# Attention and routed experts on one core: opening without moved copies, expert down product in full fp32, route weights spread by transfer, closing in halves

## What was changed

- The Python-level loop is unrolled, and the first step becomes an opening of its own for each engine. The first sequence's scores are made from query and key parts where they lie (three products of 32 rows, hi x hi, hi x lo, lo x hi), with two pairs of banks in turn; the second sequence's norm, queries and keys are made there too. Some matmuls on constants are put in between (`keep_clock`).
- The weights of the experts come in two halves on their own semaphores, the second half behind the first sequence's values; turning them is split over the opening and the first step with pairs.
- Down projection: one fp32 product in place of three fp32r ones. High and low parts of hidden are gone.
- Route weights go to DRAM and come back spread over 64 partitions by two transfers a pair, into a ring of 8; GpSimd multiplies by them (DVE did). The product with the selector is gone.
- Up has two banks in turn; gate of pairs 5 and 7 has banks of its own; x2's parts have two buffers; the residual x has its own buffer; the norm x2 is made on ACT. The lag from gate to down is 5 slots instead of 3.
- The closing norm of a sequence is moved behind the pairs of its step and into the next; the last sequence closes in two halves of tokens.

```diff
-    LAG = 3
+    OPENING_STAGES = [(hf, gp) for hf in range(2) for gp in range(HG // 2)]
+    GB, HB = 6, 4
+    LAG = 5
+    RING = 8
+    AHEAD = 2
+    AT_ONCE = 3
     EARLY, LATE = range(PAIRS // 2), range(-PAIRS // 2, 0)
     GU_TURNS, DOWN_TURNS = PAIRS // 2, PAIRS // 4
...
+        def gate_bank(e, p):
+
+            if e == LAST:
+                return gate_ps[:]
+            return {5: work_a[:], 7: score_ps[:, 0]}.get(p, gate_ps[:])
+
+        def value_banks(a):
+
+            return ((gate_ps[:], up_even[:]), (work_a[:], work_b[:]))[a] if a < 2 else (score_ps[:, 0], score_ps[:, 1])
+
+        def score_banks(s, u):
+
+            return (up_odd[:], y_ps[:]) if s == 0 and u % 2 else (score_ps[:, 0], score_ps[:, 1])
+
+        def run_steps(opening, step):
+            opening()
             step(1, 0, None, 0)
-            with eng.Fori(2, NSEQ) as a:
+            for a in range(2, NSEQ):
                 step(a, a - 1, a - 2, a - 1)
             step(None, NSEQ - 1, NSEQ - 2, NSEQ - 1)
             step(None, None, NSEQ - 1, None)
...
+            def store_route(b):
+
+                sp.wait_ge(route_t_ready, b + 1)
+                for r in range(RING):
+                    at_least(sp, route_in[r], 32 * (PAIRS // RING) * b)
+                sp.dma_start(route_dram, route_t[:]).then_inc(route_out, 16)
+                sp.wait_ge(route_out, 16 * (b + 1))
+
+            def spread_route(e, p):
+
+                n = e * PAIRS + p
+                rows = route_dram.rearrange("(p e) t -> e p t", e=2)
+                at_least(sp, hidden_ready, n + 1 - RING)
+                for half in range(2):
+                    sp.dma_start(route_wide[INNER * half:INNER * (half + 1), n % RING, :],
+                                 rows[half, p:p + 1].partition_broadcast(INNER)).then_inc(route_in[n % RING], 16)
...
+            def weigh(e, p):
                 n = e * PAIRS + p
-                pool.wait_ge(h_hi_ready, n + 1)
+                pool.wait_ge(route_in[n % RING], 32 * (n // RING + 1))
+                pool.wait_ge(gated_ready, n + 1)
                 at_least(pool, down_done, n + 1 - HB)
-                pool.tensor_tensor(h_lo[:, p % HB, :], hidden[:, p % 2, :], h_hi[:, p % HB, :].bitcast(F32),
-                                   ALU.subtract).then_inc(h_lo_ready, 1)
+                pool.tensor_tensor(hidden[:, p % HB, :], gated[:, n % GB, :], route_wide[:, n % RING, :],
+                                   ALU.mult).then_inc(hidden_ready, 1)
...
-            def hidden_high(e, p):
-                n = e * PAIRS + p
-                act.wait_ge(hidden_ready, n + 1)
-                at_least(act, down_done, n + 1 - HB)
...
                 n = e * PAIRS + p
                 dve.wait_ge(silu_ready, n + 1)
                 dve.wait_ge(up_done, n + 1)
-                dve.tensor_tensor(gated[:, p % 2, :], silu_sb[:, p % 2, :], up_ps[:], ALU.mult).then_inc(gated_ready, 1)
-
-            def weigh(e, p):
-                n = e * PAIRS + p
-                dve.wait_ge(gated_ready, n + 1)
-                dve.wait_ge(route_wide, n + 1)
-                at_least(dve, h_lo_ready, n - 1)
-                dve.tensor_tensor(hidden[:, p % 2, :], gated[:, p % 2, :], route_ps[:],
-                                  ALU.mult).then_inc(hidden_ready, 1)
...
+                        dve.tensor_scalar(y_var[:, js], y_moments[:, js, 1], EPS, None, ALU.add).then_inc(y_moments_ready, 1)
+                    for j in range(TILES):
+                        last = dve.tensor_scalar(ffn[:, j, :], ffn[:, j, :], y_moments[:, j, 0:1], None, ALU.subtract)
+                    ordered(last)
+                    dve.wait_ge(x1_less_ready, 1)
+                    for half in range(2):
+                        dve.wait_ge(y_rstd_ready, e + 1 + half)
+                        for j in range(half * HT, (half + 1) * HT):
+                            dve.scalar_tensor_tensor(out=res[:, j, :], in0=ffn[:, j, :], scalar=y_rstd[:, j:j + 1],
+                                                     in1=x1_less[:, j, :], op0=ALU.mult, op1=ALU.add).then_inc(res_ready, 1)
+                    return
+                ordered(dve.tensor_tensor(ffn, turned_y, zero_part(e), ALU.add))
+                dve.sem_inc(work_b_free, 1)
+
...
+            def own_queries_in_place():
+
+                for low in range(2):
+                    if low:
+                        dve.wait_ge(q_lo_ready, 1)
+                    else:
+                        dve.wait_ge(first_hi, 1)
+                    for h in range(HPG):
+                        dve.tensor_scalar(q_in_place[:, low, :, h, :],
+                                          (q_hi, q_lo)[low].rearrange("p (b q) -> p b q", q=QB),
+                                          own_head[:, h:h + 1], None, ALU.mult).then_inc(q_own_ready, 1)
...
+            def keep_clock(bank, count):
+
+                for _ in range(count):
+                    pe.matmul(bank, ones_bf[:], bias_zero[:], start=True, stop=True, skip_group_check=True)
...
+            def scores_in_place(u):
+
+                hf, gp = OPENING_STAGES[u]
+                banks = score_banks(0, u)
+                if u == 0:
+                    pe.wait_ge(band_in, 16)
+                    pe.wait_ge(dve_consts, DVE_SETS)
+                for i in range(2):
+                    if u > 1:
+                        pe.wait_ge(shifted_ready, 2 * (u - 2) + i + 1)
+                    pe.matmul(banks[i], ident_bf[:], band_bf[:, hf * 512:(hf + 1) * 512],
+                              start=True, stop=False, skip_group_check=True)
+
+                def product(i, b, q_low, k_low):
+                    rows = slice(QB * (2 * gp + i), QB * (2 * gp + i + 1))
+                    at = QB * (hf * HALF + b)
+                    return pe.matmul(banks[i][:, KW * b:KW * (b + 1)],
+                                     q_in_place[rows, q_low, hf * HALF + b].rearrange("p h q -> p (h q)"),
+                                     qk_split[rows, 2 + k_low, at:at + KW], start=False,
+                                     stop=bool(q_low), skip_group_check=True)
+
+                if u == 0:
+                    pe.wait_ge(q_own_ready, HPG)
+                    pe.wait_ge(first_hi, 2)
+                for i in range(2):
+                    for b in range(HALF):
+                        product(i, b, 0, 0)
+                if u == 0:
+                    keep_clock(y_ps[:], 4)
+                    pe.wait_ge(q_own_ready, 2 * HPG)
+                    pe.wait_ge(k_lo_ready, 1)
+                for i in range(2):
+                    for b in range(HALF):
+                        product(i, b, 0, 1)
+                        last = product(i, b, 1, 0)
+                    last.then_inc(scores_done, 1)
...
                     pe.wait_ge(x2_lo_ready, e + 1)
-                at_least(pe, silu_ready, n)
-                three_products(gate_ps[:], gu_hi[:, p, 0, :], gu_lo[:, p, 0, :], x2_hi[:], x2_lo[:],
+                if e < LAST and p in (5, 7):
+                    if p == 7:
+                        pe.wait_ge(shifted_ready, 2 * NSTAGE * (e + 2))
+                else:
+                    at_least(pe, silu_ready, n - 1 if e < LAST and p in (6, 8) else n)
+                three_products(gate_bank(e, p), gu_hi[:, p, 0, :], gu_lo[:, p, 0, :], x2_hi[:, e % 2], x2_lo[:, e % 2],
                                True, True).then_inc(gate_done, 1)
-                at_least(pe, gated_ready, n)
-                three_products(up_ps[:], gu_hi[:, p, 1, :], gu_lo[:, p, 1, :], x2_hi[:], x2_lo[:],
+                at_least(pe, gated_ready, n - 1)
+                three_products(up_ps[p % 2][:], gu_hi[:, p, 1, :], gu_lo[:, p, 1, :], x2_hi[:, e % 2], x2_lo[:, e % 2],
                                True, True).then_inc(up_done, 1)
...
+            def last_down(p, half):
+
+                cols = slice(half * HT * P, (half + 1) * HT * P)
+                return pe.matmul((y_ps, y_second)[half][:, cols], down_t[:, p, :], hidden[:, p % HB, cols],
+                                 start=(p == 0), stop=(p == PAIRS - 1), skip_group_check=True)
 
             def expert_down(e, p):
                 n = e * PAIRS + p
-                pe.wait_ge(h_hi_ready, n + 1)
-                pe.wait_ge(h_lo_ready, n + 1)
+                if e == LAST:
+                    if p < PAIRS - HB:
+                        pe.wait_ge(hidden_ready, n + 1)
+                        if p == 0:
+                            pe.wait_ge(y_t_ready, e)
+                        last_down(p, 0)
+                        last_down(p, 1).then_inc(down_done, 1)
+                    if p == PAIRS - 1:
+                        for q in range(PAIRS - HB, PAIRS):
+                            pe.wait_ge(hidden_ready, e * PAIRS + q + 1)
+                            last = last_down(q, 0)
+                        last.then_inc(y_half_done, 1)
+                        for q in range(PAIRS - HB, PAIRS):
```

(187 more changed lines are left out.)

501 lines of the change are left out of this document (268 added, 233 removed).

## The computation

```python
x = x + layernorm(attn(layernorm(x)))          # softmax over |query - key| <= 16, then out @ Wo + bo
x = x + layernorm(ffn(layernorm(x)))

def ffn(x):                                    # x: 2048 x 128
    scores = softmax(x @ classifier_weight.T)
    _, topk_idx = top_k(scores + bias, 6)
    w_full = zeros(T, 40).at[rows, topk_idx].add(take(scores, topk_idx) * 2.5)
    out = x * w_full[:, 32:].sum(-1, keepdims=True)
    for e in range(32):                        # inner width 64
        gate, up = split(x @ gate_up_proj[e].T)
        out += w_full[:, e:e+1] * (silu(gate) * up @ down_proj[e].T)
    return out
```

## The kernel as it stood

| What | Measured |
|---|---|
| median of 3 runs (lowest to highest) | 317.88 us (316.71 to 318.81) |
| span of the profiled execution | 318.6 us |
| PE, DVE, ACT, POOL busy | 237.6, 236.8, 162.6, 123.5 us |
| granted TensorE clock, whole span | 0.909 |
| multiplication by route weights on DVE (L757) | 64 x 685 ns |
| low part of hidden on POOL (L405) | 64 x 1307 ns |
| high part of hidden on ACT (L535) | 64 x 625 ns |

### Profiler output for the unedited kernel

The page is one execution under the profiler, slowest core; times in us unless marked ns, Lnnn a source line. Parts: engine busy times, 40 slices in busy tenths (PEclk is TensorE's granted clock), DMA queues, the critical chain, the costliest instruction groups (busy, mean ns, idle before and its releaser), DMA issues. The chain is left out here.

```text
span 318.6 us, 6281 instructions
## 1 busy us (share of the span) xinstructions
PE 237.6 (75%) x2195; PEld 176.7 (55%) x2207; DVE 236.8 (74%) x573; ACT 162.6 (51%) x262; POOL 123.5 (39%) x128
## 2 busy tenths in 40 slices
PE   0506548253879779997897999978889989899940
PEld 0206437133656458685564777656568657678820
DVE  3103889845996976989999888999996986856530
ACT  1503334051528825684389478645873484464422
POOL 4120000033041333763425577332643735675533
PEclk9965957785789997999999999999999999999995
DMA  6997311012313001023100410420003000002001
GB/s 134 238 185 133 78 28 36 2 33 53 68 25 101 1 4 35 1 55 67 25 2 1 134 33 0 105 32 7 0 26 108 3 0 0 0 19 82 1 1 33
DMA packets 30633, 15.05 MB, mean 47 GB/s; under 512 B 15722, under 2 KB 29842, under 8 KB 30482
## 3 DMA queue, kind: packets, MB, share of 16 engines
q1 hardware_dynamic: 29890, 13.37, 19.2%
q0 software_dynamic: 288, 1.31, 1.7%
q10 hardware_dynamic: 432, 0.07, 0.1%
HBM read 7.25 MB, written 1.05 MB: 26 GB/s over the span
## 5 line engine op out<-in xcount | busy, mean ns | idle before, releaser
L405 POOL TENSOR_TENSOR h_lo<-pair_sb,h_hi 128x512 fp32r<-128x512 f32 x64 | 83.6, 1307 | 111.3 <-ACT h_hi L535 111.2
L529 ACT ACTIVATE pair_sb<-gate_ps 128x512 f32<-128x512 f32 x64 | 38.2, 597 | 61.2 <-PE gate_ps L986 60.3
L750 DVE TENSOR_TENSOR pair_sb<-pair_sb,up_ps 128x512 f32<-128x512 f32 x64 | 43.5, 680 | 23.5 <-PE up_ps L986 19.0
L535 ACT ACTIVATE h_hi<-pair_sb 128x512 fp32r<-128x512 f32 x64 | 40.0, 625 | 13.8 <-DVE pair_sb L757 13.8
L757 DVE TENSOR_TENSOR pair_sb<-pair_sb,route_ps 128x512 f32<-128x512 f32 x64 | 43.8, 685 | 2.2
L1008 PE MATMUL route_ps<-route_t,select 128*128 128x512 f32 x64 | 28.1, 440 | 8.6 <-DVE pair_sb L757 7.9
L984 PE MATMUL up_ps<-x_hi,gu_hi 128*128 128x512 f32 x64 | 26.9, 420 | 5.0 <-DVE pair_sb L750 5.0
L984 PE MATMUL gate_ps<-x_hi,gu_hi 128*128 128x512 f32 x64 | 27.7, 433 | 2.9 <-ACT pair_sb L529 2.7
L984 PE MATMUL y_ps<-h_hi,down_hi 128*128 128x512 f32 x64 | 27.7, 433 | 2.3 <-POOL h_lo L405 2.2
L986 PE MATMUL gate_ps<-x_lo,gu_hi 128*128 128x512 f32 x64 | 25.7, 401 | 0.0
L366 POOL TENSOR_TENSOR x_rstd<-x_var,minus_half 128x4 f32<-128x4 f32 x4 | 4.1, 1017 | 55.5 <-DVE x_neg L631 55.5
(11 more groups left out here) (170 smaller groups left out, 467.1 us busy)
## 6 DMA issues: line engine op xcount, KB each, us to landing
qk_parts<-qk_split SPq DMA_DIRECT2D x48, 68.0 KB, 2.0
carry_kept<-carry_kept SPq DMA_DIRECT2D x4, 514.0 KB, 3.2
x_sb<-in_L_attn_x SPq DMA_DIRECT2D x4, 256.0 KB, 3.3
pair_sb<-in_L_ffn_gate_up_proj SPq DMA_DIRECT2D x4, 256.0 KB, 11.4
select<-selector POOLq DMA_DIRECT2D x1, 1024.0 KB, 10.6
carry_kept<-in_L_ffn_gate_up_proj SPq DMA_DIRECT2D x4, 256.0 KB, 7.4
heads_out<-in_L_attn_x SPq DMA_DIRECT2D x4, 256.0 KB, 2.8
out<-tail_sb SPq DMA_DIRECT2D x4, 256.0 KB, 2.3
```

Of the source, the lines that this page charges most:

```text
L405: pool.tensor_tensor(h_lo[:, p % HB, :], hidden[:, p % 2, :], h_hi[:, p % HB, :].bitcast(F32), ALU.subtract).then_inc(h_lo_ready, 1)
L529: act.activation(silu_sb[:, p % 2, :], gate_ps[:], ACT.Silu).then_inc(silu_ready, 1)
L535: act.activation(h_hi[:, p % HB, :], hidden[:, p % 2, :], ACT.Copy).then_inc(h_hi_ready, 1)
L750: dve.tensor_tensor(gated[:, p % 2, :], silu_sb[:, p % 2, :], up_ps[:], ALU.mult).then_inc(gated_ready, 1)
```

## Timing with the edit

Change in run time: -14.6%.

The changed kernel takes 270.97 us (median of 4 runs, 269.9 to 272.78); the kernel before took 317.86 beside it. The ratio is 0.8535, with a 95% interval of 0.8497 to 0.8573.

The account below looks back on a forecast made before the run. It took VectorE as full in the periods before, with TensorE and the heads-to-routing chain limiting after the change; opening 63, three periods 165, last 16 pairs 36 and closing 13 sum to 277 us, between 267 and 290.

Parts of the forecast that it names:

- Start of the scores: Opening: scores made in place start near 18 us instead of 36.5, taking 18 us off.
- The chain behind them stays: Opening, behind the scores: maxima, transposes, heads, norm and routing stay as they were; first gate put at 63 us.
- The second half of the weights may hold it a little: Opening: the second half of the weights may delay the first gate a little; first gate put at 63 us.
- Periods: First 48 pairs: VectorE loses 11 us a period, TensorE and heads-to-routing chain then limit; 55 us each, 165 for three.
- Down product in full fp32: TensorE, each pair: three products and the selector, 0.92 us, become one fp32 product of about 0.8 us at full clock.
- The last 16 pairs: Last 16 pairs, before at 2.31 us each, 37 us: forecast to take 36 us.
- Closing: After the last pairs: halves of tokens and no residual addition on GpSimd make 13 us of 15.6.
- The way to slower: Spread route weights queued behind attention's transfers: 0.75 us more wait per pair, 48 us on top, 325 us; slower 0.03.

## Looking back

### Why the prediction was right in its sum and where it missed

The forecast was 277 us, from 267 to 290; measured were 270.97 us (ratio 0.8535, 0.8497 to 0.8573). The main cause of the measured outcome is the opening: the first gate product starts at 51.05 us instead of 82.3, and that is 31.2 of the 49.6 us between the two profiled spans. About half of it is shown by a run: with the 12 transfers of query and key parts put back ahead of the first scores, which then wait for them, the first gate moved from 51.05 to 66.17 us and the kernel took 284.7 us, 13.7 more. The other half is what became shorter behind the scores, and is in part argued only.

**Start of the scores: right.** The forecast said that scores made in place start near 18 us instead of 36.5, behind the low part of the keys. They start at 17.30, with their high parts at 15.66.

**"The chain behind them stays": wrong, and this is the term that was mis-sized.** The forecast took 63 us for the first gate, that is, about the 45.8 us from scores to first gate unchanged (by its own terms, 82.3 less 18 and something for the weights, it should have said over 64). They became 33.75 (17.30 to 51.05), 12 us less: 5.8 between scores and heads and 6.2 between heads and gate. The runs split the second part. Without the constants and with the 12 transfers put back behind all weights, at a granted clock of 0.72, close to the 0.67 before, the stretch from heads to gate took 15.6 us against 20.3 before; so about 4.7 us are not the clock's. Work that was moved out of the chain of that stretch accounts for them as far as the timelines show (the second sequence's norm, queries, keys and values, and the norm of x2, 2.79 us on VectorE before and 1.65 on ScalarE after); no run put that work back. The other 1.5 go with the clock. What makes the 5.8 us between scores and heads was not split by a run; the timelines show two pairs of banks in turn and a granted clock of 1.00, where it was 0.58 from the scores to the first mixing of values before. A second path has come up level there, which the forecast did not have: the 16 transfers that spread the values are issued on the sync queue from 15.60 us on, and the first mixing of values stands still for 1.76 us, up to 29.20, until the last has landed. The scores' own path ends close by (the last probabilities are turned at 33.64 us, and the mixing that needs them starts at 34.1), so scores that start earlier still would, by these rows, bring little.

**"The second half of the weights may hold it a little": not seen.** Its transposes were through by 43 us, and the first gate waited for the low part of x2, 0.40 us, the last link of the chain from the heads. With the 12 transfers put back, issuing both halves of the weights ahead of them moved the first gate by another 2.2 us.

**Periods: right mechanism, too short.** The forecast said that VectorE, which it took as full from a stretch with 19.55 of 20 us (it is 55.84 of 60 over a whole period), loses 11 us of each period, that TensorE and the chain from heads to routing then limit, and that three periods take 165 us instead of 184. VectorE lost 11.9 us of a period (55.84 to 43.92), the three take 168.4 instead of 182.4. With the multiplication by the route weights back on VectorE the three took 6.3 us more and the kernel 279.98 us: of the 14.0 us of the periods this one move makes 6.3. The other 7.7 were not taken apart by a run. The term was short by 3.4 us in three periods, and TensorE does not work through: it is busy for 52.4 of 56.5 us. The largest part of the rest is a stop in the middle of a mixing of values, once in each period, of 3.3, 2.9 and 2.4 us (a fourth is of 0.2); the waits of TensorE from 51 to 220 us after name it first, and from 82 to 265 us before it stood fifth:

```profile
PE work_b L1171 <- issue: 8.8, 4, 3.3
PE score_ps L1211 <- DVE r_weight L906: 4.2, 4, 1.8
```

```profile
PE work_b L940 <- issue: 2.1, 1, 2.1
```

(Columns: us in all, times, longest. "issue" is time in which the engine waited for nothing that the profile shows.)

**Down product in full fp32: right, with some luck.** It was put at 0.8 us, half of a row of 1.56 us that was read as two passes at the low clock. The row does not show the clock. Where the trace shows 0.50 (with the 12 transfers put back), the like two products took 1.86 us from start to start (34.38 to 36.24), and half of that is 0.93. The chain of waits shows 0.86 us for the down product, and a pair takes 2.26 us instead of 2.31. The Trainium skill ("FP8 and Floating Point Precision", section "TensorE Precision Notes") has true fp32 go through the array in four passes; 0.86 beside 0.23 for one fp32r product agrees, with a factor of 3.7.

**The last 16 pairs: 36 forecast, 37.6 measured.** The closing norm of sequence 3 now lies behind these pairs' start. It sits on ScalarE ahead of a silu, and the chain goes through it (start, us, what):

```profile
240.18 1.02 POOL y_rstd L490
...
242.18 1.25 ACT tail_sb L576 x3
243.43 0.49 ACT pair_sb L677
243.97 0.50 PE gate_ps L1216
```

The gate that normally follows 2.26 us behind the one before came 3.5 us behind (240.45 to 243.97): 1.3 us lost once.

**Closing: 13 forecast, 12.0 measured.** The two halves of tokens, and no addition on GpSimd at the end, go the way that was said; no run took them apart.

**The way to slower: there, but hidden.** The forecast named spread route weights that come late, queued behind the attention's transfers. GpSimd does wait 36 us for them in all, and in the third period the chain runs over the sync queue from 165.4 us on, down to the transfer that the mixing of values waits for (start, us, what):

```profile
183.32 0.60 SPq L339
183.96 1.86 DMA v_own<-v_rows
...
185.96 1.44 PE work_a L1171 x94
187.60 0.92 PE work_b L1171 x54
188.51 2.37 issue
190.88 1.06 PE work_b L1171 x40
```

L339 issues the spread values, 0.6 us each, between the route weights' issues. TensorE's waits from 51 to 257 us name none for the weighted values, and 0.3 us in all for the spread values: up to the last pair the lateness is taken up, by the gated buffers and the longer lag, as it seems. Whether the queue keeps the third period from becoming shorter was not tried.

In the sum the misses stood against each other: the opening 12 us too long, the periods 3.4 and the last pairs 1.6 too short, the closing 1 too long. That 277 came as near as it did to the span of 269.0 us is in part luck: the opening alone missed by more.

**The matmuls on constants were not the main cause.** With them the granted clock is 1.00 from the first scores to the first gate. Without them the first gate came 4.2 us later, but in the profiled execution the periods gave that back: the time was 272.76 us (270.79 to 274.56), against 269.9 to 272.78. With the 12 transfers put back behind the weights two runs each show nothing for them (285.17 and 285.98 us with, 284.29 and 286.37 without). How much of the 5.8 us between scores and heads is the clock's, these runs do not say.

### What to carry to other kernels

Where an opening is one long chain, count every piece of work that leaves it, not only the wait at its head: here the scores start 19 us earlier, and the way from them to the first gate is another 12 shorter. Price a moved wait with what comes behind it too: putting 12 transfers back held the scores by 10.6 us and cost 15.1 at the first gate, as TensorE came back from its standstill at half the clock (0.50 for 13.7 us). When work leaves a full engine (11.9 us of a period here), look at what is nearly as full and at the queue that has to carry more: the period gave 3.5.

### What the runs showed that was not expected

- A delay of the opening is not passed on whole: 4.2 us at the first gate became 0 in the profiled span without the constants (1.8 in the medians), and 15.1 us became 12.7 (269.0 to 281.7 us) with the transfers back. What was given back, 4.2 and 2.4 us, is near what the stops of the next point came to less: 4.5 and 6.6 us in all, instead of 8.8.
- TensorE stops for up to 3.3 us in the midst of 128 small matmuls, once a period, with no wait that the profile shows. Before the change that was seen once behind the first gate, for 2.1 us. In all seven traces every such stop of 1 us or more behind the first gate, 19 of them, has one packet of 16 KB on the queue that the page lists as instructions, which lands 1.2 to 1.6 us before TensorE goes on. That points at the supply of instructions, which was not tried. The page's line for that queue (packets, MB, share), after:

```profile
q8 instruction: 18, 0.29, 0.5%
```

- 9.3 us of standstill brought TensorE to a granted clock of 0.50, and it stayed there through 13.7 us in which it was busy for 13.24; most of the 115 matmuls in them are small ones of 32 rows.
